# Pass-by-pass matmuls, halved swiglu weights and last FFN block, and q/k weight loads on ScalarE's queue, in a post-layer-norm layer on eight cores

**Profile.** How to read it: one execution, slowest core, us unless ns; L and a number is a source line. 1 busy time by engine, 2 the same in 40 slices (tenths; PEclk the granted TensorE clock), 3 DMA queues, 4 the chain that set the end, 5 groups by cost and what they waited for, 6 DMA issues and landing times.

```text
span 85.9 us, 1761 instructions; the slowest of 8 cores (85.0 to 85.9 us)
## 1 busy us (share of the span) xinstructions
PE 77.5 (90%) x610; PEld 60.3 (70%) x610; DVE 63.7 (74%) x117; ACT 54.2 (63%) x130; POOL 52.4 (61%) x88
## 2 busy tenths in 40 slices
PE   4999899999799899999999999999999999999400
PEld 1352366575379687979879888899878988989200
DVE  1062835999999999999999999943497668477830
ACT  4282699999898977842395752579606795570310
POOL 5114298998687998653399395896757318105910
PEclk9999999999999999999999999999999999999999
DMA  1978996009200660059000000001100011000044
GB/s 8 266 164 220 369 345 210 5 6 136 45 8 0 81 106 4 0 48 143 0 0 0 0 8 0 0 0 55 67 8 0 0 57 65 0 8 0 0 159 85
DMA packets 5464, 5.74 MB, mean 67 GB/s; under 512 B 336, under 2 KB 4944, under 8 KB 5456
## 3 DMA queue, kind: packets, MB, share of 16 engines
q1 hardware_dynamic: 3840, 4.06, 16.8%
q0 software_dynamic: 1328, 1.18, 10.1%
q10 hardware_dynamic: 288, 0.39, 1.3%
HBM read 5.77 MB, written 1.05 MB: 79 GB/s over the span
## 4 chain that ended last, share of the span: by engine, by line
PE 57%; DVE 14%; DMA 8%; POOL 7%; issue 5%; SPq 2%; ACT 1%; POOLq 1%; DVEq 0%
PE ps L419 12%; PE ps L416 12%; DMA xT_in<-x_t 8%; PE ps L446 8%; DVE rec L925 4%; PE ps L333 4%; PE ps L305 3%; PE ps L306 3%; PE ps L309 3%; PE ps L355 2%; PE ps L361 2%; PE ps L356 2%; DVE cum_kv L920 2%; DVE cum_w L911 1%; POOL h_l L1206 1%
## 5 line engine op out<-in xcount | busy, mean ns | idle before, releaser
L1206 POOL TENSOR_TENSOR h_l<-h,h_h 128x512 f16<-128x512 f32 x9 | 10.4, 1162 | 9.2 <-ACT h_h L737 9.1
L925 DVE RECIPROCAL rec<-cum_w 128x256 f32<-128x256 f32 x8 | 13.9, 1735 | 0.0
L976 DVE SCALAR_TENSOR_TENSOR h<-ps,h 128x512 f32<-128x512 f32 x12 | 8.1, 671 | 5.4 <-PE ps L419 3.3
L733 ACT ACTIVATE h<-ps 128x512 f32<-128x512 f32 x12 | 7.1, 593 | 7.2 <-PE ps L419 7.1
L419 PE MATMUL ps<-x1T_l,up_w 128*128 128x256 f16 x48 | 9.2, 273 | 0.0
L416 PE MATMUL ps<-x1T_h,gate_w 128*128 128x256 f16 x48 | 9.2, 273 | 0.0
L416 PE MATMUL ps<-x1T_h,up_w 128*128 128x256 f16 x48 | 9.2, 273 | 0.0
L419 PE MATMUL ps<-x1T_l,gate_w 128*128 128x256 f16 x48 | 9.2, 273 | 0.0
L737 ACT CAST h_h<-h 128x512 f16<-128x512 f32 x12 | 7.3, 616 | 2.2 <-DVE h L976 2.1
L355 PE MATMUL ps<-y_h,swi_hi 128*128 128x256 f16 x32 | 7.6, 272 | 0.9 <-DVE swi_lo L875 0.8
L1194 POOL TENSOR_TENSOR y<-y,rec 128x256 f32<-128x256 f32 x8 | 5.8, 726 | 3.9 <-DVE rec L925 2.1
(11 more groups left out here) (125 smaller groups left out, 225.6 us busy)
## 6 DMA issues: line engine op xcount, KB each, us to landing
xT_in<-x_t SPq DMA_DIRECT2D x3, 256.0 KB, 7.5
x_in<-x SPq DMA_DIRECT2D x3, 256.0 KB, 7.4
out<-s SPq DMA_DIRECT2D x3, 256.0 KB, 2.3
qkv_st<-w_qkv_t SPq DMA_DIRECT2D x2, 256.0 KB, 6.3
swi_st<-w_swiglu_t SPq DMA_DIRECT2D x1, 512.0 KB, 7.9
gate_w<-w_gate_t POOLq DMA_DIRECT2D x1, 384.0 KB, 6.0
up_w<-w_up_t POOLq DMA_DIRECT2D x1, 384.0 KB, 5.6
down_w<-w_down_t POOLq DMA_DIRECT2D x1, 384.0 KB, 6.2
```

Of the source, the lines that this page charges most:

```text
L733: nc.scalar.activation(h[:, k % HB], halves(GATE_BANKS[k]), ACT.Silu, scale=DEQ).then_inc(silgate_ready, 1)
L925: nc.vector.reciprocal(rec[:, g, c, :], cum_w[:, g, c, :]).then_inc(rec_ready, 1)
L976: nc.vector.scalar_tensor_tensor(h[:, k % HB], halves(UP_BANKS[k]), DEQ, h[:, k % HB], ALU.mult, ALU.mult).then_inc(h_ready, 1)
L1206: nc.gpsimd.tensor_sub(h_l[:, k], h[:, k % HB], h_h[:, k]).then_inc(h_lo_pool, 1)
```

**Timings so far.**

| what | before |
|---|---|
| time, median of 3 | 88.49 us |
| the profiled execution: its own time, its span | 87.73 us, 85.9 us |
| spans of the 8 cores | 85.0 to 85.9 us |
| TensorE matmul busy | 77.5 us (90%), 610 matmuls |
| VectorE busy | 63.7 us (74%) |
| ScalarE busy | 54.2 us (63%) |
| GpSimd busy | 52.4 us (61%) |
| the chain that ended last | TensorE 57%, VectorE 14%, DMA 8%, GpSimd 7%, issue 5% |
| TensorE's waits for `swi_lo` (L355) | 0.8 us, once |

**Reference program.**

```python
def _L0_attn_ref(x, w_qkv, w_swiglu, w_out):
    qkv = jnp.einsum('btd,ed->bte', rms_norm(x), w_qkv)
    q, k, v = jnp.split(qkv, 3, axis=-1)
    q = rms_norm(q)
    k = rms_norm(k)
    w = jnp.exp(k)
    kv = w * v
    w = jnp.cumsum(w, axis=1)
    kv = jnp.cumsum(kv, axis=1)
    y = kv / (w + 1e-06)
    y = jax.nn.sigmoid(q) * y
    uv = jnp.einsum('bte,fe->btf', y, w_swiglu)
    u, g = jnp.split(uv, 2, axis=-1)
    return x + jnp.einsum('btd,ed->bte', u * jax.nn.silu(g), w_out)
...
    gate = jnp.einsum('bsd,hd->bsh', x, wg)
    up = jnp.einsum('bsd,hd->bsh', x, wu)
    h = jax.nn.silu(gate) * up
    return jnp.einsum('bsh,dh->bsd', h, wd)
...
x = _layernorm(x + _L0_attn_ref(x, L0_attn_w_qkv, L0_attn_w_swiglu, L0_attn_w_out), axis=-1)
x = _layernorm(x + _L0_ffn_ref(x, L0_ffn_w_gate, L0_ffn_w_up, L0_ffn_w_down), axis=-1)
```

**Patch.**

- The passes of a product run one after the other over the whole bank, where before they alternated per piece; stages b and c become separate high and low stages. The program orders of all engines and the PSUM banks are new.
- Both q/k weight halves are loaded from ScalarE's queue; the second was on SyncE's. Their high parts are cast by ScalarE (q columns) and VectorE (k columns).
- The swiglu weights are cast in two halves, gate columns first.
- The v product of group 0 stands ahead of the q/k product of tile 2; the warm-up has one matmul fewer.
- The last FFN block (k = 11) is worked as two pieces of 128 hidden units each.
- Transposes and the layer norm signal per tile.

```diff
+PIECES = NK + 1
+LAST_K = NK - 1
...
-H_LO_POOL = [0, 1, 2, 3, 4, 5, 6, 8, 11]
-H_LO_DVE = [7, 9, 10]
+QK_HI_PARTS = (2, 2)
+K = slice(D, 2 * D)
+Q = slice(0, D)
+SWI = (slice(D, 2 * D), slice(0, D))
+H_LO_POOL = [0, 1, 2, 3, 4, 5, 6, 8, 10, 12, 11]
+H_LO_DVE = [7, 9]
...
+        def piece(q):
+
+            if q < LAST_K:
+                return q, slice(0, 2)
+            return LAST_K, slice(q - LAST_K, q - LAST_K + 1)
...
-            load_qkv("qk1", slice(1, 2), QK)
...
+            def b_pass(bank, first_col, g, y_part, w_part, opens=False, closes=False):
+                for j in range(2):
+                    cols = slice(first_col + j * P, first_col + (j + 1) * P)
+                    for c in range(KC):
+                        last = mm(halves(bank)[:, j, :], w_part[:, c, cols], y_part[:, g, c, :],
+                                  start=(opens and j == 0 and c == 0), stop=(closes and c == KC - 1),
+                                  skip_group_check=True)
                 return last
...
+            def stage_d(q, w, bank, filled):
+
+                g = piece(q)[0] // JP
+                pe.wait_ge(x1T_hi, g + 1)
+                d_pass(q, w, bank, x1T_h, opens=True)
+                pe.wait_ge(x1T_lo, g + 1)
+                d_pass(q, w, bank, x1T_l, closes=True).then_inc(filled, 1)
...
+            def last_part_e(t, q):
+
+                k, part = piece(q)
+                i, rows_t, w = part.start, slice(t * P, (t + 1) * P), down_w[:, 2 * (k % JP) + part.start, :]
+                pe.wait_ge(h_hi, q + 1)
+                mm(f_tile(LAST, t), h_h[:, k, i, rows_t], w, start=False, stop=False, skip_group_check=True)
+                wait_h_lo(pe, q)
+                return mm(f_tile(LAST, t), h_l[:, k, i, rows_t], w, start=False, stop=(q == PIECES - 1),
+                          skip_group_check=True)
...
+            first_qk_high(0, 0)
+            first_qk_high(1, 0)
+            first_qk_low(0, 0)
+            first_qk_low(1, 0)
+            first_qk_high(0, 1)
+            first_qk_high(1, 1)
+            first_qk_low(0, 1)
+            first_qk_low(1, 1)
+            stage_v(0)
             stage_qk(1, 0)
-            stage_v(0)
             stage_qk(1, 1)
...
+            stage_e_low(8)
+            pe.wait_ge(silgate_ready, 13)
             stage_e_high(9)
+            stage_e_high(10)
+            stage_e_low(10)
             stage_e_low(9)
+            last_part_e(0, LAST_K)
+            last_stage_e(0)
+            last_part_e(1, LAST_K)
             last_residual2(1)
-            last_stage_e(0)
             last_stage_e(1)
...
-            load_first_weights()
+            load_qk_weights(0)
+            load_qk_weights(1)
```

More of the change, by code:

```diff
@@ L35 @@
 LAST = NG - 1
[L39 to L54, removed]
-H_LO_POOL = [0, 1, 2, 3, 4, 5, 6, 8, 11]
-H_LO_DVE = [7, 9, 10]
+XT_BANKS = (7, 2)
+QK_BANKS = (5, 0, 3, 4, 1, 6, 5, 4)
+V_BANKS = (6, 2, 3, 1)
+W_BANKS = (7, 7, 7, 2)
+KV_BANKS = (5, 2, 3, 0)
+TQ_BANKS = (7, 2, 6, 5)
+G_BANKS = (7, 0, 4, 1)
+U_BANKS = (0, 2, 3, 4)
+O_BANKS = (2, 1, 0, 4)
+X1_BANKS = (4, 1, 3, 6)
+GATE_BANKS = (3, 4, 3, 6, 4, 2, 6, 3, 0, 1, 3, 2, 7)
+UP_BANKS = (7, 6, 1, 7, 5, 0, 4, 5, 2, 5, 6, 3, 2)
+F_BANKS = (2, 7, 4)
+LAST_F_BANKS = (0, 7)
+F_CLOSED_HIGH, F_CLOSED_LOW = (), (2, 5, 8)
+QK_HI_PARTS = (2, 2)
[4 more added lines that the diff above has]
+H_LO_DVE = [7, 9]
 def post_ln_layer_kernel(nc, x, x_t, w_qkv_t, w_swiglu_t, w_out_t, w_gate_t, w_up_t, w_down_t, out):
@@ L300, in stage_qk @@
                 pe.wait_ge(xT_hi[g], 1)
-                if g == 1:
-                    for c in range(KC):
-                        pe.wait_ge(qk_lo_done[c], 1)
                 for c in range(KC):
+                    pe.wait_ge(qk_hi_done[c], QK_HI_PARTS[c])
                     mm(dst, xT_h[:, c, tile_rows(n)], qkv_hi[:, c, QK], start=(c == 0), stop=False)
+                for c in range(KC):
+                    pe.wait_ge(qk_lo_done[c], 1)
                     mm(dst, xT_h[:, c, tile_rows(n)], qkv_lo[:, c, QK], start=False, stop=False)
@@ L310, in stage_qk, with v_pass, transposed @@
                 last.then_inc(qk_filled, 1)
+            def v_pass(g, x_part, w_part, opens=False, closes=False):
+                for t in range(TT):
+                    for c in range(KC):
+                        last = mm(halves(V_BANKS[g])[:, t, :], x_part[:, c, tile_rows(g * TT + t)], w_part[:, c, V],
+                                  start=(opens and t == 0 and c == 0), stop=(closes and c == KC - 1),
+                                  skip_group_check=True)
+                return last
             def stage_v(g):
                 if g == 0:
-                    pe.wait_ge(first_xT_lo, TT)
-                    pe.wait_ge(v_hi_done, 1)
-                    pe.wait_ge(v_lo_done, 1)
+                    pe.wait_ge(first_xT_hi, TT)
                 else:
                     pe.wait_ge(xT_hi[g], 1)
+                pe.wait_ge(v_hi_done, 1)
+                v_pass(g, xT_h, qkv_hi, opens=True)
+                if g == 0:
+                    pe.wait_ge(first_xT_lo, TT)
+                else:
                     pe.wait_ge(xT_lo[g], 1)
+                v_pass(g, xT_l, qkv_hi)
+                pe.wait_ge(v_lo_done, 1)
+                v_pass(g, xT_h, qkv_lo, closes=True).then_inc(v_filled, 1)
+            def transposed(bank, src, ready, first, filled):
                 for t in range(TT):
-                    cols = tile_rows(g * TT + t)
-                    dst = halves(V_BANKS[g])[:, t, :]
+                    pe.wait_ge(ready, first + t)
                     for c in range(KC):
[L325 to L332, removed]
                         last = nc.tensor.transpose(halves(bank)[:, c, t * P:(t + 1) * P],
@@ L350, in stage_t_kv @@
[L350 to L362, removed]
-                return last
@@ L365, in stage_b_first @@
-            def stage_b_first(g):
-                if g == 0:
-                    pe.wait_ge(swi_lo_done, 1)
+                transposed(KV_BANKS[g], kv[:, g % 2], kv_ready, TT * g + 1, kvT_filled)
+            def b_pass(bank, first_col, g, y_part, w_part, opens=False, closes=False):
+                for j in range(2):
+                    cols = slice(first_col + j * P, first_col + (j + 1) * P)
+                    for c in range(KC):
+                        last = mm(halves(bank)[:, j, :], w_part[:, c, cols], y_part[:, g, c, :],
+                                  start=(opens and j == 0 and c == 0), stop=(closes and c == KC - 1),
+                                  skip_group_check=True)
+                return last
@@ L387, in stage_c @@
-            def stage_c(g):
-                if g == 0:
-                    pe.wait_ge(wo_lo_done, 1)
-                pe.wait_ge(p_hi, g + 1)
[L392 to L401, removed]
+                pe.wait_ge(swi_hi_done, 1)
@@ new lines, in stage_b_gate_high, with stage_b_gate_low, stage_b_up_high @@
+                b_pass(G_BANKS[g], D, g, y_h, swi_hi, opens=True)
+                pe.wait_ge(swi_lo_done, 1)
+                b_pass(G_BANKS[g], D, g, y_h, swi_lo)
+            def stage_b_gate_low(g):
+                pe.wait_ge(y_lo, g + 1)
+                b_pass(G_BANKS[g], D, g, y_l, swi_hi, closes=True).then_inc(g_filled, 1)
+            def stage_b_up_high(g):
+                pe.wait_ge(y_hi, g + 1)
+                pe.wait_ge(swi_hi_done, 2)
+                b_pass(U_BANKS[g], 0, g, y_h, swi_hi, opens=True)
+                pe.wait_ge(swi_lo_done, 2)
+                b_pass(U_BANKS[g], 0, g, y_h, swi_lo)
@@ new lines, in stage_b_up_low, with c_pass @@
+            def stage_b_up_low(g):
+                pe.wait_ge(y_lo, g + 1)
+                b_pass(U_BANKS[g], 0, g, y_l, swi_hi, closes=True).then_inc(u_filled, 1)
+            def c_pass(g, p_part, w_part, opens=False, closes=False):
+                for t in range(TT):
+                    for c in range(KC):
+                        last = mm(halves(O_BANKS[g])[:, t, :], p_part[:, g, c, t * P:(t + 1) * P], w_part[:, c, :],
+                                  start=(opens and t == 0 and c == 0), stop=(closes and c == KC - 1),
+                                  skip_group_check=True)
+                return last
@@ L403, in stage_x, with stage_c_high, stage_c_low @@
+            def stage_c_high(g):
+                pe.wait_ge(p_hi, g + 1)
+                pe.wait_ge(wo_hi_done, 1)
+                c_pass(g, p_h, wo_hi, opens=True)
+                pe.wait_ge(wo_lo_done, 1)
+                c_pass(g, p_h, wo_lo)
+            def stage_c_low(g):
+                pe.wait_ge(p_lo, g + 1)
+                c_pass(g, p_l, wo_hi, closes=True).then_inc(o_filled, 1)
             def stage_x(g):
-                pe.wait_ge(x1_ready, g + 1)
-                transposed(X1_BANKS[g], x_in[:, g * TT:(g + 1) * TT], x1T_filled)
@@ L408, in stage_d, with d_pass @@
-            def stage_d(k, w, bank, filled):
```

(230 more changed lines are left out.)

226 lines of the change are left out of this document (93 added, 133 removed).

**Forecast.** VectorE was taken as the limit in 16 to 37 us, TensorE from about 37 us on. The sum was 88.49 - 0.9 (head) - 0.3 (middle) + 0.3 (tail) = 87.6 us, range 86.4 to 88.9.

**After the run.** Run time went down by 0.54%.

The changed kernel takes 88.26 us (median of 11) against 88.43 us for the kernel before. In some executions the cores of one die run at a lower granted clock (six of these eleven, four of them at 97.1 to 98.7 us), and the ratios here and the times of the experiments leave such executions out. The ratio is 0.9946, with a 95% interval of 0.992 to 0.9972: about 0.5 us faster. That is inside the predicted range and in the predicted direction, but the path there was another one.

What follows compares the result with a forecast made beforehand.

Steps and rivals of the forecast that it cites:

- TensorE bounds the kernel from 37 us on: From about 37 us to the end: TensorE, busy 17.55 of 17.6 us in 60 to 77.6 us, gets the same matmuls reordered; no gain.
- The head: Before VectorE's long run at 13.05 us: earlier load, shorter cast and v matmuls moved ahead start that run 0.9 us earlier.
- The v product ahead of tile 2: In the head: VectorE waited 1.66 us for the v matmuls; putting them before tile 2's six matmuls helps gain 0.9 us.
- The middle: Halved swiglu weights remove most of a 0.8 us wait; 0.3 us of it counted as gain, VectorE being the limit there.
- The tail: After the last matmul: outputs close 0.65 us apart, not 0.87; second statistics start 0.5 us after it, not 0.2; loses 0.3 us.
- The way to a slower kernel: TensorE waits of 0.4 us in the filled stretch, contending loads eating the head's gain, and the tail's 0.3 us: 89.2 us.

**Why the prediction was right in the time and wrong in the head.**

The main cause of the measured 0.5% is a difference of two things. The new order of the stages, with its halved casts and blocks, won about 1.3 us between VectorE's first kv product and TensorE's end (18.17 to 17.33 us and 43.22 to 42.78 us, medians of the cores), and the move of the second q/k weight load to ScalarE's queue took most of it back. With that load alone put back on SyncE's queue the changed kernel's ratio to before was 0.9824 instead of 0.9946. No run tells the parts of the new order from one another.

- **TensorE bounds the kernel from 37 us on, and nothing is gained there.** Nearly right: TensorE stayed full with the same busy time, but the stretch to its end became 0.44 us shorter, of which 0.32 us are gaps between issues that closed (0.68 to 0.36 us on core 5).
- **The head: the load is issued 0.4 us earlier, the cast is shorter, the v product comes first, so VectorE's run starts 0.9 us earlier.** This is the step that failed: the run started 1.54 us later (median, 12.91 to 14.45 us). The cast was shorter (0.42 against 0.63 us) but not earlier, at a median of 7.44 against 7.06 us; of the eight cores only core 5, whose rows I had read, had it clearly earlier. I followed only the transfer that was moved, and not the one it shares the DMA engines with. The second x tile came late, TensorE idled for it on seven of the eight cores (1.85 us on the slowest), and it worked at half rate, the 1.2 GHz level, until 9.6 to 11.7 us, also on seven, though not the same ones. On core 5, which did not idle there, what kept the rate low is not shown. With four warm-up matmuls in that wait instead of one, the x tile was about as late (median 5.94 against 6.06 us) but the matmuls ran at the full rate, the run started 1.31 us earlier and the ratio was 0.9852. So the larger part of the delay is the clock, not the tile's lateness itself.
- **The v product ahead of tile 2 starts the run earlier.** This failed too, apart from the queue: with the load put back on SyncE's queue the run started at 13.02 us against 12.91 us before, so none of the 0.9 us came. The wait for the v product that I had read on core 5 released the run on three of the eight cores only; on the other five it was `wk`, the exponentials of k from ScalarE. In the changed kernel it is `wk` on all eight, and on core 5 it starts 2.75 us after ScalarE's first square of the q/k product, against 2.77 us before, which the change does not shorten.
- **The queue is the cause, not the order.** With only the queue changed in the kernel before, VectorE's run started 0.88 us later and two executions took 89.22 and 89.40 us, against a median of 88.58 us.
- **The middle: 0.3 us.** The mechanism (less waiting around the swiglu weights and transposes) was right, its size wrong: VectorE's stretch was 0.84 us shorter, and the larger piece was 0.58 us between the first kv product and the first scan, which I had not counted.
- **The tail: the last two outputs close closer together, a loss of 0.3 us.** Right in kind, 0.2 us in size: VectorE's end came 2.25 us instead of 2.03 us after TensorE's, as the statistics of the second tile start 0.41 us instead of 0.20 us after the last matmul.
- **The way to a slower kernel: new waits of TensorE in the filled stretch, and contending loads that eat the gain of the head.** The waits did not come; one gap of 0.2 us for GpSimd's residue of the halved last block is there, and two others went. The contention did come, and cost 1.43 us at the first kv product (14.45 against 13.02 us with the load put back), where there was no gain to eat.

The sum of 87.6 us was right to 0.7% by luck, because two errors cancelled in part: 2.4 us too good in the head (0.9 us earlier against 1.5 us later) and 1.0 us too little for the order. What is left of the two, 1.4 us, is more than the 0.7 us by which the median missed; the last stretch, from VectorE's end to the end of the span, was 0.58 us shorter in this trace, but 3.16, 2.58, 3.01 and 2.64 us in four kernels whose ends differ little, so that I count it as scatter, and the trace of before was of an execution of 87.73 us, 0.76 us under its median. What share of the 0.5 us is owed to each cannot be told closer from single traces.

**What to carry to other kernels.**

Where a load is moved to another queue, look for what lands later, not only for what lands earlier: the transfer that the compute waits for first should not share the DMA engines with one that is needed later (here that cost 0.9946 against 0.9824). Before moving one engine's work up, look at what else releases the waiting instruction, and on more than one core: here ScalarE stood right behind the v product. Where TensorE must wait in a head for data that may come late, give the wait enough dummy matmuls to outlast the late case, as on the slowest core an idle 1.85 us was followed by 3.3 us at half rate. At the end, put the pass that completes an earlier group ahead of those of the last one, so that its statistics are out of the way: moving that pass four passes later cost 1.7%.

**What the hardware showed that I had not expected.**

- A load moved to a second queue made a load on the first queue land later. With two 256 KB loads on ScalarE's queue beside two 128 KB x tiles on SyncE's, the second tile's transposes started at 5.85 to 7.05 us, against 4.99 to 5.81 us with one load there, in the same order of issue for the tiles. The Trainium skill, "DMA: Bandwidth & Descriptors", Queues, rings and completion order, says that the two queues are rings on the same 16 engines, which each take turns between the rings by packets; the late tile agrees with that, though no run measures each queue's share.
- The clock fell after the idle stretch, not in it: on the slowest core TensorE was idle from 4.8 to 6.7 us, worked at the full rate again at 7.0 us (0.38 us for a matmul), and the granted clock went to 0.50 at 7.7 us, until about 11.1 us.
- On the five cores whose matmuls started 0.43 us apart until 9.6 to 10.5 us the row of the granted clock read 1.00 (on core 6 in every window from 6 to 11 us). In these traces the column shows a fall of the clock, and at the start of the kernel the spacing of the starts is the better witness.
